# 64-row products in every head group, and one maximum read for two visible key blocks

## The chip, the cores and the metric

The kernel runs on the 8 cores of one Trainium2 chip, one program per core and nothing exchanged between them. The metric is device microseconds of the slowest core. Cores 0 to 3 take the first sequence of the batch, cores 4 to 7 the second; a core owns every fourth quarter of each 128-row tile as its queries and computes the keys and values of its whole sequence.

## What is computed

Input x is 2 x 2048 x 256. Three layers follow each other: a mixture of eight experts whose gate must exceed 0.5, causal attention with 16 heads of size 16, and the same experts again.

```python
x = x + 0.5 * ffn(layernorm(x))
x = x + attn(layernorm(x))
x = x + 0.5 * ffn(layernorm(x))

# attn: q, k = gelu(concat(plain, rope(rotated))), heads of 16
scores = einsum('bhqd,bhkd->bhqk', q, k) / sqrt(16)
scores = where(causal, -inf, scores)
out = einsum('bhqk,bhkd->bhqd', softmax(scores), v)
# ffn: gates = softmax(x @ Wr.T + br); mask = gates > 0.5
# h = einsum('btc,edc->bted', x, We) + be; return einsum('bted,bte->btd', h, mask)
```

## The kernel before

A core has 512 queries (Q, in QT = 4 tiles `a` of 128) and 2048 keys (4 blocks `c` of 512, BLK). The heads form G = 4 groups of four (HG); a group has two pairs, and a pair shares one 128-partition tile: head 2p in partitions 0 to 63, head 2p+1 in 64 to 127. The 48 upper rows of each half hold the head's keys or queries split into a rounded part and a rest, since the products read rounded 32-bit values; two more hold the negated maximum, so that the score product subtracts it. The queries lie in `qs0` (groups 0, 1) and `qs1` (groups 2, 3), which have a slot for each head of a pair with zeros in the other head's half. `ROW_GROUPS = (1, 2, 3)` says which groups' score products read 64 rows instead of 128; the maxima of group g do so when g - 1 is in it, so those of groups 2 and 3.

Stages by time in the profiled execution: to 68 us the first experts (a router over all rows, then only the rows that chose an expert are gathered, computed and scattered); to about 125 four blocks of projections, in which 21 of group 0's maximum products are placed; to 145 the stacking of the rotated keys into `ks1` (8 steps of four products, two maxima between each) with fold 0; to about 247 the softmax of the four groups; then the output projection and the last experts.

**Maxima.** The softmax subtracts each query's exact maximum. A step `("max", g, h, a, c)` is one product of a query tile with a key block into one of the banks 4, 5, 7 of PSUM (`SHARED`, used in turn), which VectorE reads into one number per query: `reduce_max` (L1481) where all keys are visible (c < a), an addition of the mask and a maximum in one instruction (L1484) on the diagonal (c = a). A group has 40. A slot number `n` counts the uses of the ring; `slot.before` is the event that frees the bank. `m_fold` (L1538) takes the maximum over the blocks and splits it in two; GpSimd makes the low half (L787), TensorE turns it (`m_turn`, L1207), VectorE copies the row, and a DMA stores it into the queries. Group g + 1's maxima run beside group g's softmax.

**Softmax.** For each unit (a pair of key tiles, nine units in groups 0 to 2, sixteen in group 3) TensorE makes `scores` for pair p = 0 and p = 1 (L1221, mask L1225), ScalarE the exponential of each (L903), and two units later TensorE the product with the values (`pv`, L1238). `o_out` and `o_turn` (L1247, L1556) finish a group.

**Order.** `attention_steps` writes one list that all engines follow, each taking its own steps. A clock per engine in estimated us decides after each score or value step how many maxima are taken (`take`, `fill`). Engines run their queues in order.

**GpSimd** zeroes `qs0` (L674, L676) before it computes the first normalisation's inverse roots (L684, L686), and `qs1` (L778, L780) before fold 0.

## Time and profile before

| | |
|---|---|
| time, median of 3 runs | 302.82 us (300.0 to 319.96) |
| the profiled execution | 300.5 us |
| its span, slowest core (core 0) | 299.0 us; other cores 296.0 to 298.1 |
| TensorE busy | 258.6 us (86%), 1721 products |
| VectorE busy | 190.5 us (64%) |
| ScalarE busy | 144.2 us (48%) |
| GpSimd busy | 64.4 us (22%) |
| maximum reads | L1481 96 x 684 ns, L1484 64 x 685 ns |
| maximum products | L1086 160, 61.5 us |

Products are pipelined, and the ends of products are modelled, so TensorE's busy time says little about how near it is to its rate: the distance from one start to the next says more. A row "PE" is a product, "PEld" the load of its stationary operand. An idle time is given with what ended it.

### The profile page before, as it was taken

The numbers are of one execution on the slowest core, as the hardware profiler recorded it, in microseconds if no ns is written. First come the engines' busy times: TensorE is split into PE (matmuls) and PEld (weight loads), VectorE is DVE, ScalarE is ACT, GpSimd is POOL, SyncE is SP. The second block draws the span as 40 slices with busy tenths as digits, with TensorE's granted clock in tenths as the row PEclk, the third lists the DMA queues.
The fourth block names the chain that finished last, engine by engine and source line by source line (L and its number), as shares of the span: only waits on it lengthen the run. The fifth ranks groups of instructions, "written<-read, shape, count | busy, mean of one in ns | idle before, by whom it ended". The sixth has DMA issues, their size and how long they took to land.

```text
span 299.0 us, 4795 instructions; the slowest of 8 cores (296.0 to 299.0 us)
## 1 busy us (share of the span) xinstructions
PE 258.6 (86%) x1721; PEld 156.0 (52%) x1721; DVE 190.5 (64%) x498; ACT 144.2 (48%) x213; POOL 64.4 (22%) x96
## 2 busy tenths in 40 slices
PE   3779266929899998898999999999999999989995
PEld 1324124713566765476567655554455445666673
DVE  2580595640157779889888899998994012346874
ACT  0045600000768684687665545655558887522100
POOL 9830032140137564670000210000000001001000
PEclk9959969975999999999799999999999999999999
DMA  5999843016302200000410000000000000000000
GB/s 149 196 336 206 193 153 91 0 42 171 112 2 70 71 0 0 2 0 0 98 30 2 1 2 2 0 3 4 0 2 4 0 2 1 2 0 3 18 35 18
DMA packets 13211, 15.14 MB, mean 51 GB/s; under 512 B 1926, under 2 KB 10638, under 8 KB 13168
## 3 DMA queue, kind: packets, MB, share of 16 engines
q1 hardware_dynamic: 12800, 14.00, 18.2%
q0 software_dynamic: 384, 0.80, 0.9%
q8 instruction: 15, 0.25, 0.4%
q14 instruction: 12, 0.10, 0.1%
HBM read 11.70 MB, written 3.80 MB: 52 GB/s over the span
## 4 chain that ended last, share of the span: by engine, by line
PE 71%; DVE 13%; issue 5%; POOL 4%; ACT 3%; DMA 2%; POOLq 0%; DVEq 0%; ACTq 0%
PE psum L1086 12%; PE psum L1238 10%; PE psum L1221 8%; PE psum L1306 7%; PE psum L1003 4%; PE psum L988 3%; DVE pmax L1481 3%; PE psum L1142 2%; PE psum L1128 2%; PE psum L1162 2%; PE psum L1096 2%; PE psum L1097 2%; PE psum L960 2%; DVE unread_max L1484 2%; DMA gxn<-xn_d,idx 2%
## 5 line engine op out<-in xcount | busy, mean ns | idle before, releaser
L903 ACT ACTIVATE prob<-psum 128x1024 f32<-128x1024 f32 (+15 forms) x86 | 70.5, 846 | 41.3 <-PE psum L1225 40.3
L1086 PE MATMUL psum<-ks,qs 128*128 128x512 f32 (+1 forms) x160 | 61.5, 469 | 5.0 <-DVE pmax L1481 2.1
L1481 DVE TENSOR_REDUCE pmax<-psum 128x1 f32<-128x512 f32 x96 | 61.1, 684 | 6.3 <-PE psum L1086 5.9
L1221 PE MATMUL psum<-qs,ks 64*128 64x32 f32 (+24 forms) x256 | 43.4, 331 | 0.9 <-ACT prob L903 0.8
L1484 DVE CUSTOM_DVE_ANT_0 unread_max<-psum,mask_q 128x512 f32<-128x512 f32 x64 | 41.9, 685 | 3.3 <-PE psum L1086 2.8
L1086 PEld LDWEIGHTS psum<-ks,qs 128*128 128x128 f32 (+1 forms) x160 | 26.6, 189 | 21.0 <-issue 8.9
L1238 PE MATMUL psum<-prob,vg 128*17 128x512 f32 (+15 forms) x512 | 37.5, 396 | 0.0
L1221 PEld LDWEIGHTS psum<-qs,ks 64*128 64x128 f32 (+1 forms) x256 | 30.6, 188 | 13.0 <-ACT prob L903 6.6
L960 PE MATMUL psum<-before,ones_b 128*128 128x512 bf16 x50 | 17.3, 522 | 11.0 <-DMA xn_d<-xn,idx 6.4
L1306 PE MATMUL psum<-wet_r,ks 128*128 128x512 f32 x96 | 25.2, 407 | 0.0
L1225 PE MATMUL psum<-mask_right,mask_left 64*128 64x32 bf16 (+3 forms) x172 | 20.6, 194 | 0.0
L787 POOL TENSOR_TENSOR mhl<-nmax,mhl 128x16 f32<-128x16 f32 x4 | 0.9, 223 | 90.6 <-DVE mhl L1541 90.6
L1306 PEld LDWEIGHTS psum<-wet_r,ks 128*128 128x128 f32 x96 | 17.3, 189 | 4.5 <-issue 0.9
L1238 PEld LDWEIGHTS psum<-prob,vg 128*17 128x17 f32 x512 | 10.6, 96 | 14.7 <-issue 12.7
L960 PEld LDWEIGHTS psum<-before,ones_b 128*128 128x128 bf16 x50 | 6.1, 127 | 20.9 <-issue 14.4
L1508 DVE TENSOR_TENSOR vg<-psum,bv_s 128x256 f32<-128x256 f32 x16 | 6.0, 419 | 15.8 <-PE psum L1142 15.8
L1225 PEld LDWEIGHTS psum<-mask_right,mask_left 64*128 64x128 bf16 (+1 forms) x172 | 10.2, 95 | 5.4 <-issue 2.1
L684 POOL TENSOR_TENSOR rstd<-mean_var,eps_s 128x4 f32<-128x4 f32 (+1 forms) x8 | 1.8, 227 | 45.1 <-DVE mean_var L1577 42.0
L756 POOL TENSOR_TENSOR qs<-gel_q,qs 16x512 fp32r<-16x512 f32 x8 | 10.2, 1280 | 5.8 <-ACT qs L892 5.2
L1003 PE MATMUL psum<-wet_r,xh_a 128*128 128x512 f32 x32 | 10.5, 408 | 0.4 <-DVE xl_a L1390 0.4
L1331 DVE BATCH_NORM_STATS2 stats<-xs 128x6 f32<-128x256 f32 x16 | 5.6, 413 | 7.2 <-POOL sel L663 4.6
L1371 DVE SCALAR_TENSOR_TENSOR x_own<-psum,half_mask,x_own 128x256 f32<-128x256 f32 x16 | 7.7, 482 | 3.2 <-PE psum L1306 3.2
(200 smaller groups left out, 393.4 us busy)
## 6 DMA issues: line engine op xcount, KB each, us to landing
xs<-x_dram SPq DMA_DIRECT2D x4, 512.0 KB, 7.9
wet_s<-wet_dram SPq DMA_DIRECT2D x4, 512.0 KB, 14.5
xn_d<-xs SPq DMA_DIRECT2D x4, 512.0 KB, 10.1
xs<-xn_d SPq DMA_DIRECT2D x4, 512.0 KB, 7.1
cos_s<-cos_t_dram SPq DMA_DIRECT2D x4, 256.0 KB, 3.2
sin_s<-sin_t_dram SPq DMA_DIRECT2D x4, 256.0 KB, 3.9
x_d<-x_dram SPq DMA_DIRECT2D x1, 512.0 KB, 12.4
x_own<-x_d SPq DMA_DIRECT2D x4, 128.0 KB, 4.6
```

Of the source, the lines that this page charges most:

```text
L756: pool.tensor_tensor(query, gel_q[rows, :, :], query.bitcast(F32), ALU.subtract).then_inc(bs["query"], 1)
L903: act.activation(prob[:, prob_slot(g, i), 2 * p:2 * p + 2, 0:unit.width], psum[:, 2 * p:2 * p + 2, 0:unit.width], ACT.Exp, scale=SCALE).th ...
L960: pe.matmul(psum[:, 7, :], ones_b[:, :], before[:, :].unsqueeze(1).to_broadcast([P, TPB, P]), start=True, stop=True)
L988: last = pe.matmul(psum[0:NE, 4 + n % 2, :], wrt_s[:, k, :], xnT_of(n)[:, k, :], start=(k == 0), stop=(k == KT - 1))
L1003: last = pe.matmul(psum[:, q % RING, :], x_of(u, x, k), wet_r[:, w, k, c * BLK:(c + 1) * BLK], start=(n == 0), stop=(n == 3 * KT - 1))
L1086: pe.matmul(psum[:, slot.bank, :], qpair(g, h // 2)[rows, h % 2, a * P:(a + 1) * P], kpair(g, h // 2)[rows, c * BLK:(c + 1) * BLK], start= ...
L1221: pe.matmul(psum[:, 2 * p + x, at:at + Q - OWN * j], kpair(g, p)[rows, j * P:(j + 1) * P], qpair(g, p)[rows, x, OWN * j:Q], start=(at == 0 ...
L1225: last = pe.matmul(first_columns(psum[:, 2 * p + x, :], unit), mask_left[rows, :], mask_right[rows, :].unsqueeze(1).to_broadcast([rows.sto ...
L1238: last = pe.matmul(psum[h * VW:h * VW + VC, 6, OWN * j:Q], vg[:, j, g * HG + h, :], prob[:, prob_slot(g, i), h, at:at + Q - OWN * j], star ...
L1306: last = pe.matmul(psum[:, q % RING_OWN, :], (xh_e, xl_e)[x][:, k, a * P:(a + 1) * P], wet_r[:, w, k, c * BLK:(c + 1) * BLK], start=(n == ...
L1481: dve.reduce_max(best, psum[:, slot.bank, :], AX_X).then_inc(c_read, 1)
L1484: dve.tensor_tensor_reduce(out=unread_max[:, slot.n % 2, :], in0=psum[:, slot.bank, :], in1=mask_q[:, :], scale=1.0, scalar=LOWEST, op0=AL ...
```

## The change

1. Every score and maximum product reads the 64 rows of its head (`head_rows`). `qs0` and `qs1` lose the slot per head: a pair's queries lie once, in 128 partitions. ScalarE's two half copies become one (L892, L918), GpSimd's four memsets go.
2. In groups 1 to 3, for query tiles 2 and 3 (`JOINED`), blocks 0 and 1 are both wholly visible. A step `excess` makes q k0 - q k1 in one bank from two accumulated products, with `negative_keys`, a negated copy of block 1's keys, as one of them. ScalarE copies its positive part to SBUF (`copied`, 4 places). The maximum step of block 1 then adds this to q k1 and takes the maximum, which is that of both blocks; block 0 has no step of its own. A group has 32 reads and 8 excesses. The blocks are taken from the diagonal down.
3. GpSimd makes the negated keys: those of groups 1 and 2 before the steps of the list, those of group 3 after fold 1.
4. The planner's costs are new (a read 0.7, an excess 0.4 on TensorE and 0.6 on ScalarE). The conditional branch of the first experts uses the semaphores of the other units; `att` and `x_own` lie behind `qs1` now.

```diff
-ROW_GROUPS = (1, 2, 3)
+JOINED = (2, 3)
+COPIES = 4
...
+def joined_max_steps(g):
+
+    steps = []
+    for a in range(QT):
+        for p in range(PAIRS):
+            heads = range(2 * p, 2 * p + 2)
+            if a in JOINED:
+                steps += [("excess", g, h, a, 1) for h in heads]
+            steps += [("max", g, h, a, c) for c in range(a, 0 if a in JOINED else -1, -1) for h in heads]
+    return steps
...
-        later += max_steps(g, range(QT)) + [("m_fold", g)]
+        later += joined_max_steps(g) + [("m_fold", g)]
...
+        elif step[0] == "excess":
+            clock["pe"] += 0.4
+            clock["act"] = max(clock["act"], clock["pe"]) + 0.6
+            if later[0][0] == "excess":
+                take()
         else:
-            clock["pe"] += 0.22
-            clock["dve"] = max(clock["dve"], clock["pe"]) + 0.56
+            clock["pe"] += 0.2
+            clock["dve"] = max(clock["dve"], clock["pe"]) + 0.7
...
+            if e[0] == "excess":
                 bank = banks[slot % len(banks)]
-                numbered.append((*e, Slot(slot, bank, filled.get(bank))))
-                slot += 1
-                filled[bank] = ("read", slot)
+                numbered.append((*e, Slot(slot, bank, filled.get(bank), copy_read.get(copies - COPIES, 0), copies)))
+                held[e[1:5]] = copies
+                slot, copies = slot + 1, copies + 1
+                filled[bank] = ("copied", copies)
+            elif e[0] in ("max", "m_turn", "o_turn"):
+                bank = banks[slot % len(banks)]
+                copy = held.pop(e[1:5], None) if e[0] == "max" else None
+                numbered.append((*e, Slot(slot, bank, filled.get(bank), reads, copy)))
+                slot, reads = slot + 1, reads + 1
+                if copy is not None:
+                    copy_read[copy] = reads
+                filled[bank] = ("read", reads)
...
-        qs0 = sb("qs0", [P, G, 2, Q], F32R)
+        qs0 = sb("qs0", [P, G, Q], F32R)
...
+            copied = sbd("copied", [P, COPIES, BLK])
+            negative_keys = sbd("negative_keys", [P, 2, PAIRS, BLK], F32R)
...
-            pool.memset(qs0[HALF:P, :, 0, :].bitcast(F32), 0.0).then_inc(s_zero, 1)
-            pool.wait_ge(s_zero, 1)
-            pool.memset(qs0[0:HALF, :, 1, :].bitcast(F32), 0.0).then_inc(s_zero, 1)
-            pool.wait_ge(s_zero, 2)
             pool.memset(vg[:, :, :, HD:VC], 1.0).then_inc(s_vpad, 1)
...
-            pool.memset(qs1[HALF:P, :, 0, :].bitcast(F32), 0.0).then_inc(s_zero, 1)
-            pool.wait_ge(s_zero, 3)
-            pool.memset(qs1[0:HALF, :, 1, :].bitcast(F32), 0.0).then_inc(s_zero, 1)
-            pool.wait_ge(s_zero, 4)
+            def negate(g):
+
+                for p in range(PAIRS):
+                    pool.tensor_scalar(negative_keys[:, g % 2, p, :], kpair(g, p)[:, BLK:2 * BLK].bitcast(F32), -1.0, None,
+                                       ALU.mult).then_inc(c_negative, 1)
+
+            negate(1)
+            pool.wait_ge(bs["stacked"], 2 * STACKS)
+            negate(2)
...
                     if g == 1:
+                        negate(3)
...
-                for x in range(2):
-                    half = slice(HALF * x, HALF * (x + 1))
-                    act.copy(qs0[half, :, x, n * OWN_BLK:(n + 1) * OWN_BLK], gel_q[half, :, :]).then_inc(bs["high_q"], 1)
+                act.copy(qs0[:, :, n * OWN_BLK:(n + 1) * OWN_BLK], gel_q[:, :, :]).then_inc(bs["high_q"], 1)
...
+                elif e[0] == "excess":
+                    slot = e[5]
+                    act.wait_ge(c_slot, slot.n + 1)
+                    after(act, c_read, slot.read)
+                    act.activation(copied[:, slot.copy % COPIES, :], psum[:, slot.bank, :], ACT.Relu).then_inc(c_copied, 1)
...
-                    for x in range(2):
-                        half = slice(HALF * x, HALF * (x + 1))
-                        act.copy(qs1[half, pairs, x, :], psum[half, pairs, :]).then_inc(bs["stacked"], 1)
+                    act.copy(qs1[:, pairs, :], psum[:, pairs, :]).then_inc(bs["stacked"], 1)
...
-                rows = slice(HALF * (h % 2), HALF * (h % 2 + 1)) if g - 1 in ROW_GROUPS else slice(0, P)
-                pe.matmul(psum[:, slot.bank, :], qpair(g, h // 2)[rows, h % 2, a * P:(a + 1) * P],
+                rows = head_rows(h % 2)
+                pe.matmul(psum[:, slot.bank, :], qpair(g, h // 2)[rows, a * P:(a + 1) * P],
                           kpair(g, h // 2)[rows, c * BLK:(c + 1) * BLK], start=True, stop=True).then_inc(c_slot, 1)
 
+            def excess(e):
+                _, g, h, a, c, slot = e
+                rows, query = head_rows(h % 2), qpair(g, h // 2)
+                pe.wait_ge(c_negative, PAIRS * g)
+                bank_free(slot.before)
+                pe.matmul(psum[:, slot.bank, :], query[rows, a * P:(a + 1) * P], negative_keys[rows, g % 2, h // 2, :],
+                          start=True, stop=False)
+                pe.matmul(psum[:, slot.bank, :], query[rows, a * P:(a + 1) * P], kpair(g, h // 2)[rows, 0:BLK],
+                          start=False, stop=True).then_inc(c_slot, 1)
...
-                            rows = slice(HALF * x, HALF * (x + 1)) if g in ROW_GROUPS else slice(0, P)
+                            rows = head_rows(x)
                             pe.matmul(psum[:, 2 * p + x, at:at + Q - OWN * j], kpair(g, p)[rows, j * P:(j + 1) * P],
-                                      qpair(g, p)[rows, x, OWN * j:Q], start=(at == 0), stop=False, skip_group_check=True)
+                                      qpair(g, p)[rows, OWN * j:Q], start=(at == 0), stop=False, skip_group_check=True)
...
+                if slot.copy is not None:
+                    dve.wait_ge(c_copied, slot.copy + 1)
+                    above = copied[:, slot.copy % COPIES, :]
+                    dve.tensor_tensor_reduce(out=above, in0=psum[:, slot.bank, :], in1=above, scale=1.0, scalar=LOWEST,
+                                             op0=ALU.add, op1=ALU.max, accum_out=best).then_inc(c_read, 1)
+                elif c < a:
...
+                        first = 1 if g and a in JOINED else 0
+                        dve.tensor_reduce(nmax[:, g % 2, :, a], pmax[:, g % 2, :, a, first:a + 1], AX_X,
                                           ALU.max, negate=True).then_inc(c_fold, 1)
```

GpSimd's queue at the start of the program, up to the first inverse roots (L684 before, L714 after). Before:

```order
L663 MEMSET sel 128x1
L671 AFFINE_SELECT selects<-selects 128x4x16 x12
L674 MEMSET qs0 64x4x512
L676 MEMSET qs0 64x4x512
L678 MEMSET vg 128x256
L684 TENSOR_TENSOR rstd<-mean_var,eps_s 128x4
```

After:

```order
L697 MEMSET sel 128x1
L705 AFFINE_SELECT selects<-selects 128x4x16 x12
L708 MEMSET vg 128x256
L714 TENSOR_TENSOR rstd<-mean_var,eps_s 128x4
L716 TENSOR_TENSOR rstd<-rstd,neg_half 128x4
```

The two memsets of `qs0` between the selections and the inverse root are gone.

GpSimd's queue from the last roped rows to the low half of the folds (`mhl`, L787 before, L820 after). Before:

```order
L763 TENSOR_TENSOR ks1<-gel_r,ks1 128x512
L763 TENSOR_TENSOR part_q<-gel_r,part_q 128x128
L778 MEMSET qs1 64x4x512
L780 MEMSET qs1 64x4x512
L787 TENSOR_TENSOR mhl<-nmax,mhl 128x2x2x4 x2
L792 TENSOR_TENSOR x_own<-x_own,bo_s 128x256 x4
```

After:

```order
L793 TENSOR_TENSOR ks1<-gel_r,ks1 128x512
L793 TENSOR_TENSOR part_q<-gel_r,part_q 128x128
L809 TENSOR_SCALAR negative_keys<-ks0 128x512 x2
L809 TENSOR_SCALAR negative_keys<-ks1 128x512 x2
L820 TENSOR_TENSOR mhl<-nmax,mhl 128x2x2x4 x2
L809 TENSOR_SCALAR negative_keys<-ks1 128x512 x2
```

The two memsets of `qs1` are replaced by four negations, of which the second two read `ks1`, which the stacking loop fills.

TensorE's queue where group 1's softmax begins: scores `psum<-qs0,ks0`, masks, values `psum<-prob,vg`, and the maxima of group 2, `psum<-ks1,qs1`. Before:

```order
L1086 MATMUL psum<-ks1,qs1 128x512 x2
L1221 MATMUL psum<-qs0,ks0 128x512 x2
L1225 MATMUL psum<-mask_right,mask_left 128x32 x2
L1086 MATMUL psum<-ks1,qs1 128x512 x2
L1221 MATMUL psum<-qs0,ks0 128x480 x2
L1221 MATMUL psum<-qs0,ks0 128x32 x2
L1225 MATMUL psum<-mask_right,mask_left 128x2x32 x2
L1086 MATMUL psum<-ks1,qs1 128x512
L1238 MATMUL psum<-prob,vg 17x256 x4
L1086 MATMUL psum<-ks1,qs1 128x512 x2
L1221 MATMUL psum<-qs0,ks0 128x480 x2
L1221 MATMUL psum<-qs0,ks0 128x32 x2
```

After:

```order
L1265 MATMUL psum<-qs0,ks0 128x512 x2
L1269 MATMUL psum<-mask_right,mask_left 128x32 x2
L1127 MATMUL psum<-negative_keys,qs1 128x512
L1129 MATMUL psum<-ks1,qs1 128x512
L1127 MATMUL psum<-negative_keys,qs1 128x512
L1129 MATMUL psum<-ks1,qs1 128x512
L1119 MATMUL psum<-ks1,qs1 128x512 x2
L1282 MATMUL psum<-prob,vg 17x288 x4
L1282 MATMUL psum<-prob,vg 17x224 x4
L1119 MATMUL psum<-ks1,qs1 128x512 x2
L1265 MATMUL psum<-qs0,ks0 128x512 x2
L1269 MATMUL psum<-mask_right,mask_left 128x32 x2
```

Each pair of heads now has four products of an excess ahead of its maxima, and the same number of maxima after them.

ScalarE's queue from the last query copy (`qs1`) into the softmax; `prob` is an exponential, `copied` the positive part. Before:

```order
L911 ACTIVATE ks1<-psum,cols_s 128x2x512 x8
L918 CAST qs1<-psum 64x2x512 x4
L903 ACT_TABLE_LOAD
L903 ACTIVATE prob<-psum 128x1024 x16
L903 ACTIVATE prob<-psum 128x2x256 x2
L903 ACTIVATE prob<-psum 128x1024 x3
L924 COPY osb<-psum 128x512
```

After:

```order
L947 ACTIVATE ks1<-psum,cols_s 128x2x512 x8
L952 CAST qs1<-psum 128x1024 x2
L934 ACT_TABLE_LOAD
L934 ACTIVATE prob<-psum 128x1024
L940 ACTIVATE copied<-psum 128x512 x2
L934 ACTIVATE prob<-psum 128x1024 x3
L940 ACTIVATE copied<-psum 128x512 x2
L934 ACTIVATE prob<-psum 128x1024
L940 ACTIVATE copied<-psum 128x512 x2
L934 ACTIVATE prob<-psum 128x1024 x3
L940 ACTIVATE copied<-psum 128x512 x2
L934 ACTIVATE prob<-psum 128x1024 x8
```

The copies of the positive part stand in pairs behind an exponential.

## Rows read from the trace of the kernel before

**Rows 1.** The page, part 4: the chain that ended last, shares by engine.
```profile
PE 71%; DVE 13%; issue 5%; POOL 4%; ACT 3%; DMA 2%; POOLq 0%; DVEq 0%; ACTq 0%
```
**Rows 2.** Busy times by stage: from:to, length, engine busy (count), TensorE clock, DMA, GB/s.
```profile
144.00:170.00 26.00, 25.79 (x189) 17.91 (x189) 21.61 (x52) 15.09 (x15) 0.07 (x1) 0.93 0.16 37
186.00:201.00 15.00, 14.21 (x145) 8.22 (x143) 13.98 (x36) 8.81 (x9) 0.22 (x1) 1.00 0.00 1
```
**Rows 3.** Instructions in order of time: start, us, engine, line, operation, [idle before, releaser].
```profile
193.47 3.08 DVE L1481 TENSOR_REDUCE pmax<-psum 128x1 f32<-128x512 f32 x5 [0.24 <-PE psum L1086]
...
196.83 0.69 DVE L1484 CUSTOM_DVE_ANT_0 unread_max<-psum,mask_q 128x512 f32<-128x512 f32 x1 [0.27 <-PE psum L1086]
...
197.11 1.94 ACT L903 ACTIVATE prob<-psum 128x1024 f32<-128x1024 f32 x2 [0.98 <-PE psum L1225]
```
**Rows 4.** The same view: first scores of group 0, of group 1, of group 2's unit 5.
```profile
145.40 1.05 PE L1221 MATMUL psum<-qs,ks 128*128 128x512 f32 x2
...
176.79 0.72 PE L1221 MATMUL psum<-qs,ks 64*128 64x512 f32 x2
...
226.81 0.50 PE L1221 MATMUL psum<-qs,ks 64*128 64x320 f32 x4
```
**Rows 5.** The same view, TensorE: group 0's products with 128 rows, group 1's with 64.
```profile
153.76 0.71 PE L1221 MATMUL psum<-qs,ks 128*128 128x448 f32 x4
154.31 0.23 PE L1225 MATMUL psum<-mask_right,mask_left 128*128 128x64 bf16 x2
...
195.31 1.06 PE L1238 MATMUL psum<-prob,vg 128*17 128x416 f32 x16
196.30 0.50 PE L1086 MATMUL psum<-ks,qs 64*128 64x512 f32 x2
196.63 0.40 PE L1221 MATMUL psum<-qs,ks 64*128 64x352 f32 x4
196.86 0.21 PE L1225 MATMUL psum<-mask_right,mask_left 64*128 64x64 bf16 x2
```
**Rows 6.** Groups of instructions by line and shape, ScalarE.
```profile
L924 ACT COPY osb<-psum 128x512 f32<-128x512 f32 x3 | 1.8, 585 | 0.0
```
**Rows 7.** In order of time, TensorE: 128-row neighbours, then a change of shape.
```profile
129.86 0.62 PE L1086 MATMUL psum<-ks,qs 128*128 128x512 f32 x2
130.32 0.40 PE L1096 MATMUL psum<-ks,selects 128*128 128x512 f32 x1
...
175.87 0.50 PE L1086 MATMUL psum<-ks,qs 64*128 64x512 f32 x2
176.30 0.50 PE L1221 MATMUL psum<-qs,ks 128*128 128x256 f32 x2
...
194.91 0.47 PE L1086 MATMUL psum<-ks,qs 64*128 64x512 f32 x1
```
**Rows 8.** The same view, ScalarE: the last copy of the stacking loop.
```profile
137.04 1.12 ACT L911 ACTIVATE ks<-psum,cols_s 128x1024 fp32r<-128x1024 f32 x1 [0.28 <-PE psum L1097]
```
**Rows 9.** The same view, the first normalisation; then the last block's transfer.
```profile
5.91 0.36 DVE L1335 BATCH_NORM_AGGREGATE mean_var<-stats 128x2 f32<-128x6 f32 x4
...
8.96 1.80 POOL L676 MEMSET qs<- 64x2048 f32 x1
...
11.24 0.21 POOL L684 TENSOR_TENSOR rstd<-mean_var,eps_s 128x4 f32<-128x4 f32 x1
...
12.60 1.38 DVE L1324 TENSOR_SCALAR xs<-xs,mean_var,rstd 128x256 f32<-128x256 f32 x4 [2.06 <-POOL rstd L686]
...
xs<-x_dram SPq DMA_DIRECT2D x1, 512.0 KB, 12.0
```
**Rows 10.** Busy times by stage: the router's first four products, at half clock.
```profile
18.90:22.30 3.40, 3.40 (x4) 0.27 (x2) 2.18 (x7) 1.01 (x1) 1.02 (x1) 0.50 1.11 355
```
**Rows 11.** GpSimd: the difference of fold 0 in time; a subtraction's group.
```profile
139.35 0.22 POOL L787 TENSOR_TENSOR mhl<-nmax,mhl 128x16 f32<-128x16 f32 x1 [6.22 <-DVE mhl L1541]
...
L744 POOL TENSOR_TENSOR part<-gel_k,part 128x512 fp32r<-128x512 f32 x4 | 5.1, 1270 | 17.4 <-ACT part L883 17.4
```

124 lines of the change are left out of this document (61 added, 63 removed).

## The prediction

> **What bounds the kernel now.** I read the chain that ended last first: TensorE holds 71% of it, VectorE 13% [rows 1]. A share of the whole hides who is late in a stage, so next come busy times by stage [rows 2]. From 186 to 201 VectorE is busy 93%; from 144 to 170, in group 0's softmax, it has 83% and TensorE all of it, at a mean clock of 0.93. So the maxima have two bounds, and I measure their pieces. Back to back, maximum reads start every 0.615 us: five take 3.08 us. Exponentials take 0.92 us apiece (two in 1.94, the last of them 1.02) [rows 3].
>
> A budget of the long stretch, from the first scores (145.40) to those of group 2, unit 5 (226.81), 81.4 us [rows 4]. Slots 52 to 164 lie in it: 109 maximum reads and four turns; three reads are in hand at its start. VectorE's work is 112 x 0.615 = 68.9, and 4.3 for three folds (0.55 each), two maximum turns (0.67) and two output turns (0.65): 73.2 us. Up to 176.79, group 1's first scores, it is 40 reads, a fold and a turn, 25.8 us of work in 31.4; from there 69 reads and the other extras, 45.5 us in 50.0. So of the 8 us without work most lie in group 0, where 128-row products make TensorE late.
>
> **The change, part by part.** *Fewer reads.* Each (group, query tile 2 or 3, head) of groups 1 to 3 loses one read, 24 in all. 85 + 3 reads remain in the stretch: 54.1 + 4.3 = 58.4 us.
>
> *The bubble of a pair.* The order puts two excesses and then two maxima (E E M M) through three banks. VectorE has at most three unread banks ahead of them. The excesses take the first two that come free, so the first M can only use the third, freed by the last read in hand. VectorE then idles from there to the new result: 0.53 us from the product's start (196.30) to the read (196.83) [rows 3, 5] and about 0.1 for the release, 0.65 us; 12 times 7.8 us. A product of exponentials and values (0.99 us, 195.31 to 196.30, [rows 5]) follows four of the pairs directly, with two reads in hand (1.23) against 0.99 + 0.53 and a slot's issue: 0.6 us each; it follows five after one more read, 0.25 each: 3.6 us. The second M needs the bank that ScalarE copies. The nearest price is a 128x512 copy, 0.585 us [rows 6]. Two products (0.23 + 0.53 us to the result), the copy and a release free the bank 1.45 us after the excess began. Counted from the same moment, VectorE ends its reads in hand at 1.2, the bubble at 1.85 and the first M at 2.45, so the second M's product must start by 1.9: the copy is hidden while ScalarE is idle, and up to an exponential (1.02) late where not. ScalarE's total, 43 x 0.92 + 24 x 0.5 + 1.2 = 53 us, is no bound by itself. The order rows show no table load between exponentials and copies: none is charged.
>
> *64-row products in group 0.* Four score products took 0.55 us (153.76 to 154.31) with 128 rows, 0.23 (196.63 to 196.86) with 64; a pair of maxima 0.46 (129.86 to 130.32) against 0.33 (196.30 to 196.63) [rows 5, 7]. A unit of group 0 becomes 0.98 + 2 x 0.31 (masks included) + 4.5 x 0.17 = 2.4 us of TensorE, under VectorE's. I leave 1.0 us for the low clock at its start. Up to group 2's last fold that is 58.4 + 7.8 + 3.6 + 1.0 = 70.8 us; unit 4's scores precede its end by 1.6. The maxima now end a unit earlier, so one unit paced by exponentials, 2.1 us, is added to come to unit 5: 71.3. Of the 4.5 us without work after group 0 I let 2.0 stay, for excesses that meet an exponential: 73.3. **Stretch: 81.4 - 73.3 = -8.1**, bounds -13 (no second bubble, nothing left over) to -2 (half an exponential late in each pair, 6 us).
>
> *64-row maxima of group 0 among 128-row products.* Here the trace speaks against the change. In the stacking loop all products have 128 rows and cost 0.23 each: with the one ahead, a pair is 0.69 us. Where the shape changes, a 512-column product holds the next 0.40 (194.91 to 195.31), and a 64-row pair holds a 128-row product 0.43 (175.87 to 176.30) [rows 5, 7]: 0.83. That is +0.15 per pair. TensorE paces the stacking loop, since ScalarE waits 0.28 for it each time [rows 8]: 8 x 0.15 = +1.2 us. In the four blocks are eight such runs of maxima, of which two have four or more products and lose nothing: +0.9. **+2.1**, bounds -2.4 (pairs overlap as in group 1, 21 x 0.115) to +3.0. The Trainium skill, TensorEngine Tiling (Array Packing), section Tiling Modes, says that a change of tiling mode drains TensorE; the trace agrees with its 0.40 and 0.43 us. That page's Theoretical Speedup, up to twice for 64 rows, taken alone would make this term -2.4 and the sum 4.5 us less.
>
> *GpSimd's zeroing goes at the start.* rstd (11.24) stood behind two memsets of 1.8 us; the statistics were ready at 6.27 [rows 9]. Without the memsets it starts at 7.6 and ends at 8.95. VectorE, busy with block 1 to 10.53, then normalises at 10.55 instead of 12.60: 2.05 us. The last block lands 12.0 us after its issue at 3.3, at 15.3; its statistics ran at 16.75, so at least 1.4 us stays for it. All of it is on the chain up to the router. TensorE's clock is 0.50 from 18.9 to 22.3 after its gap, and the four products there take 3.4 us, half of it extra [rows 10]. The gap gets shorter, so some may come back. **-2.1**, bounds -3.7 to -1.0 (a transfer late).
>
> *GpSimd's negation before the fold.* Four of six negations are queued before the low half of fold 0, and two of them wait for the last stacking copy, which ends at 138.16 (137.04 + 1.12); the fold's difference ran at 139.35 [rows 8, 11]. A negation is not in the trace: 1.27 us for a 128x512 subtraction [rows 11] is my upper bound, half of it the lower. Two are 2.54, so the difference comes at 140.75, 1.4 us late; I take it, as the nearest row. Behind it on TensorE are the turn and all maxima after it, then the store of the row and the first scores. **+1.4**, bounds 0 to 1.6. The last two, for group 3, have 20 us of cover. The shorter query copies of ScalarE lie beside the other engines' work: nothing; were that cover gone, they would give 0.6 us a block.
>
> Sum, against the profiled execution's own 300.5 us: 300.5 - 8.1 + 2.1 - 2.1 + 1.4 = **293.8**. That execution is close to the fastest of the three runs (300.0) and 0.8% under their median. The tail from group 3's unit 3 on is issued in the same order.
>
> **Rivals.** *Bubbles refill.* If the second bubbles and the leftovers vanish and TensorE keeps its clock in the head: 293.8 - 3.6 - 2.0 - 1.6 = 286.6. For it: VectorE had 91% with four or five reads a unit. Against: three banks, two of them without work for it.
> *Copies behind exponentials*, the other side. In each of the 12 pairs both copies stand behind an exponential that has just begun; the second M waits, TensorE in order behind it holds the next scores, and ScalarE then starves. At 1.0 us per pair, +12: 305.8. It decides from 6.7 / 12 = 0.56 us per pair. For it: exponential, two copies, exponential are adjacent on ScalarE. Against: an excess can start only as reads in hand end, 0.7 and 1.3 us after the scores, and its result comes 0.76 later, when their exponential (0.5 to 1.5 us after them) is nearly over.
> *Group 0 gives nothing*: its pairs overlap less while banks come singly, and the low clock lasts: +5, 298.8.
>
> **Chances.** Forecast 0.52 (290 to 297), refilled bubbles 0.18 (284 to 290), group 0 gives nothing 0.18 (297 to 301), blocked copies 0.12 (301 to 307). Range 286 to 301: it leaves out half of the second and the last, 0.2. A measurement of this kernel can tell about 2%, 6 us, from no change. The limit is 294.5 from 300.5 and 296.8 from the median, so two thirds of the forecast's chance and the refilled case are faster, 0.53; only the tail of the last is slower, 0.06; 0.41 within.
>
> **What would show it.** VectorE: 136 maximum reads, idle near 0.65 us before the first M of a pair, first scores to group 2's unit 5 near 73 us. ScalarE: 24 copies near 0.6 us. TensorE: a stacking period of 1.55, not 1.40 us. GpSimd: the first rstd at 7.6, and fold 0's difference 2.6 us after the last stacking copy. The forecast is wrong if copies wait a full exponential, if VectorE's idle per pair is over 1.2 us, or if the head gives nothing.

## The result, and the profile of the changed kernel

| | before | changed |
|---|---|---|
| median of the runs (lowest to highest), us | 302.2 (300.0 to 320.0) | 311.0 (308.9 to 311.7) |
| ratio to before, 95% interval | | 1.029 [1.024, 1.034] |
| profiled execution, slowest core, us | 299.0 | 309.2 |
| the same, mean of the eight cores | 297.2 | 304.8 |

The change makes the kernel 2.9% slower: 311.0 us where 293.8 was forecast, outside the range of 286 to 301. The run of 320.0 us is of a slower state that some executions fall into, and ratios leave such runs out.

The page of the changed kernel: the chain's shares by engine, which answer to [rows 1], and three of its groups.

```profile
PE 72%; DVE 9%; DMA 6%; ACT 5%; issue 5%; POOL 1%; SPq 1%; DVEq 0%; ACTq 0%; POOLq 0%
...
L1119 PE MATMUL psum<-ks,qs 64*128 64x512 f32 x136 | 51.5, 520 | 5.8 <-ACT copied L940 2.6
L1533 DVE CUSTOM_DVE_ANT_0 unread_max<-psum,mask_q 128x512 f32<-128x512 f32 x64 | 42.1, 687 | 13.8 <-PE psum L1119 13.6
...
L1527 DVE CUSTOM_DVE_ANT_0 copied<-psum,copied 128x512 f32<-128x512 f32 x24 | 15.9, 687 | 6.2 <-PE psum L1119 6.2
```

The 136 reads are there (64 + 48 + 24), and VectorE works less. But it now stands idle for 13.8 us ahead of its masked reads alone, always for a product of TensorE, and TensorE in turn waits for `copied`, ScalarE's copies. The busy times by stage say when, to set beside [rows 2]: columns as there, the first and third stage the same, the second the first half of group 0's softmax.

```profile
144.00:170.00 26.00, 24.07 (x114) 13.93 (x115) 15.88 (x42) 13.38 (x16) 0.56 (x2) 0.61 0.14 37
150.00:168.00 18.00, 17.54 (x82) 10.30 (x86) 11.59 (x30) 10.30 (x13) 0.00 (x0) 0.53 0.20 52
186.00:201.00 15.00, 13.79 (x115) 6.95 (x114) 10.58 (x32) 9.47 (x14) 0.00 (x0) 1.00 0.00 1
```

Two losses show. VectorE's share from 186 to 201 falls from 93 to 71% at full clock, so a stage that nothing disturbs has lost its pace. And in group 0 TensorE's granted clock is 0.61 from 144 to 170, where it was 0.93 in [rows 2]; from 150 to 168 it is 0.53, so nearly all of that is the lower level of 1.2 GHz. A third stands at the fold. ScalarE's last stacking copy, GpSimd's negations and its difference of fold 0, then the turn on TensorE, in order of time (beside [rows 8, 11]):

```profile
140.23 1.12 ACT L947 ACTIVATE ks<-psum,cols_s 128x1024 fp32r<-128x1024 f32 x1 [0.45 <-PE psum L1140]
...
141.43 2.94 POOL L809 TENSOR_SCALAR negative_keys<-ks 128x512 fp32r<-128x512 f32 x2 [7.61 <-ACT ks L947]
144.34 0.22 POOL L820 TENSOR_TENSOR mhl<-nmax,mhl 128x16 f32<-128x16 f32 x1
...
144.62 1.02 PE L1251 MATMUL psum<-ident,mhl 128*8 128x128 f32 x4 [2.10 <-POOL mhl L820]
```

Two negations take 2.94 us, the fold's difference waits behind them, and TensorE idles 2.10 us. The stretch of [rows 4] ends with scores of width 320, which are unit 6's (512 - 6 x 32) and not unit 5's as the prediction called them; between the same two places it is now:

```profile
151.20 1.11 PE L1265 MATMUL psum<-qs,ks 64*128 64x512 f32 x2
...
236.01 0.48 PE L1265 MATMUL psum<-qs,ks 64*128 64x320 f32 x4
```

84.8 us, after 81.4 before and 73.3 forecast. The stretch is 3.4 us longer and begins 5.8 us later.

**One table for all runs.** For each profiled execution I take the starts of the exponentials on every core. The columns are the first one (how long the head took), then the distances to group 1's, 2's and 3's first exponential (one group's softmax each), all as means of the eight cores; then the time at half clock (the lower level, 1.2 GHz) that the trace records from 140 to 175 us, the mean again. Groups 1 and 2 repeat to 0.1 us from core to core, save in e1 and e9; the head spreads by 2 to 12 us over cores, and its mean lies between 148.8 and 150.1 in the five kernels whose head is the changed one's. A ratio is to the kernel before in the same batch of runs. Medians of different batches compare less well: the kernel before itself took 302.2, 301.9 and 302.1 us in three batches and 300.6 in that of e13 to e15.

| kernel | median | ratio [interval] | head | group 0 | group 1 | group 2 | half clock |
|---|---|---|---|---|---|---|---|
| before | 302.2 | | 145.1 | 30.5 | 30.7 | 25.4 | 1.3 |
| changed | 311.0 | 1.029 [1.024, 1.034] | 149.5 | 30.4 | 32.9 | 25.5 | 17.5 |
| e2 64 rows everywhere, no more | 303.2 | 1.007 [1.003, 1.012] | 148.4 | 29.0 | 30.7 | 25.4 | 9.0 |
| e3 64 rows from group 0's scores on | 300.1 | 0.994 [0.990, 0.998] | 145.9 | 29.1 | 30.7 | 25.4 | 9.8 |
| e8 e3, zeroing later | 300.7 | 0.995 [0.992, 0.999] | 145.9 | 28.9 | 30.7 | 25.4 | 8.5 |
| e6 changed, not joined | 303.5 | 1.002 [0.998, 1.007] | 147.1 | 29.1 | 30.7 | 25.4 | 9.0 |
| e1 changed, negation behind the fold | 307.3 | 1.020 [1.011, 1.029] | 146.6 | 31.1 | 33.5 | 25.5 | 14.1 |
| e5 changed, spare products | 308.8 | 1.024 [1.016, 1.033] | 148.7 | 30.2 | 32.9 | 25.5 | 10.7 |
| e7 changed, E M E M | 312.3 | 1.035 [1.028, 1.041] | 150.1 | 30.7 | 34.5 | 23.6 | 18.3 |
| e9 changed, copied twice | 335.2 | 1.112 [1.103, 1.120] | 148.8 | 37.8 | 42.1 | 33.1 | 25.7 |
| e13 changed, no copies | 301.6 | 1.000 [0.996, 1.005] | 149.1 | 28.4 | 29.7 | 23.6 | 14.9 |
| e14 e13, no differences | 294.5 | 0.973 [0.967, 0.980] | 149.1 | 25.4 | 26.3 | 21.7 | 12.9 |
| e10 changed, differences spaced | 309.0 | 1.022 [1.017, 1.026] | 151.9 | 27.8 | 32.2 | 25.1 | 14.6 |
| e11 e10 and e1 | 305.1 | 1.009 [1.006, 1.012] | 149.2 | 27.9 | 32.2 | 25.2 | 9.8 |
| e12 e11, 128-row head | 303.0 | 1.004 [1.001, 1.007] | 147.7 | 27.8 | 32.2 | 25.1 | 9.8 |
| e15 e12, groups 1 and 3 joined | 301.4 | 1.001 [0.998, 1.004] | 143.7 | 32.0 | 29.5 | 25.1 | 10.2 |

Of the 7.6 us by which the cores' mean grew, 4.4 lie in the head, 2.2 in group 1, 0.9 behind the last exponential (38.8 to 39.7), the rest in small pieces. The 0.9 stays unexplained.

### The profile page after: what moved, and what is told of

It is laid out like the page before. It is cut to its first block, busy times and chain, and to the rows that moved or that the text cites. A ratio compares the mean times of both kernels' runs of the same rounds, so it can differ in the third digit from the quotient of the medians.

```text
span 309.2 us, 4920 instructions; the slowest of 8 cores (301.6 to 309.2 us)
## 1 busy us (share of the span) xinstructions
PE 267.5 (86%) x1745; PEld 153.1 (49%) x1745; DVE 178.1 (58%) x498; ACT 150.4 (49%) x231; POOL 65.8 (21%) x98
## 4 chain that ended last, share of the span: by engine, by line
PE 72%; DVE 9%; DMA 6%; ACT 5%; issue 5%; POOL 1%; SPq 1%; DVEq 0%; ACTq 0%; POOLq 0%
PE psum L1282 10%; PE psum L1119 10%; PE psum L1350 7%; PE psum L1265 7%; PE psum L1037 4%; PE psum L1139 3%; PE psum L1184 3%; PE psum L1140 3%; PE psum L1022 3%; PE psum L1204 2%; PE psum L1170 2%; DMA xs<-x_dram 2%; PE psum L1127 2%; ACT prob L934 2%; DMA xs<-xn_d 2%
## 5 line engine op out<-in xcount | busy, mean ns | idle before, releaser
L934 ACT ACTIVATE prob<-psum 128x1024 f32<-128x1024 f32 (+15 forms) x86 | 69.1, 846 | 32.0 <-PE psum L1269 31.8
L1119 PE MATMUL psum<-ks,qs 64*128 64x512 f32 x136 | 51.5, 520 | 5.8 <-ACT copied L940 2.6
L1533 DVE CUSTOM_DVE_ANT_0 unread_max<-psum,mask_q 128x512 f32<-128x512 f32 x64 | 42.1, 687 | 13.8 <-PE psum L1119 13.6
L1265 PE MATMUL psum<-qs,ks 64*128 64x32 f32 (+15 forms) x256 | 41.5, 347 | 1.3 <-ACT prob L934 1.0
L1119 PEld LDWEIGHTS psum<-ks,qs 64*128 64x128 f32 x136 | 20.6, 201 | 28.9 <-issue 15.7
L1530 DVE TENSOR_REDUCE pmax<-psum 128x1 f32<-128x512 f32 x48 | 31.3, 686 | 5.6 <-PE psum L1119 5.5
L1265 PEld LDWEIGHTS psum<-qs,ks 64*128 64x128 f32 x256 | 27.3, 199 | 12.3 <-ACT prob L934 7.6
L1350 PE MATMUL psum<-wet_r,ks 128*128 128x512 f32 x96 | 26.3, 421 | 0.0
L1269 PE MATMUL psum<-mask_right,mask_left 64*128 64x32 bf16 (+1 forms) x172 | 21.7, 198 | 0.0
L1527 DVE CUSTOM_DVE_ANT_0 copied<-psum,copied 128x512 f32<-128x512 f32 x24 | 15.9, 687 | 6.2 <-PE psum L1119 6.2
L820 POOL TENSOR_TENSOR mhl<-nmax,mhl 128x16 f32<-128x16 f32 x4 | 0.9, 222 | 82.7 <-DVE mhl L1591 82.7
L1282 PEld LDWEIGHTS psum<-prob,vg 128*17 128x17 f32 x512 | 10.7, 97 | 14.2 <-issue 11.9
L940 ACT ACTIVATE copied<-psum 128x512 f32<-128x512 f32 x24 | 13.1, 601 | 2.7 <-PE psum L1129 2.7
L1269 PEld LDWEIGHTS psum<-mask_right,mask_left 64*128 64x128 bf16 x172 | 10.7, 96 | 5.2 <-issue 1.4
L714 POOL TENSOR_TENSOR rstd<-mean_var,eps_s 128x4 f32<-128x4 f32 (+1 forms) x8 | 1.9, 234 | 50.7 <-DVE mean_var L1627 46.0
L786 POOL TENSOR_TENSOR qs<-gel_q,qs 16x512 fp32r<-16x512 f32 x8 | 10.2, 1275 | 6.9 <-ACT qs L923 6.4
```

Of the source, the lines that this page charges most:

```text
L934: act.activation(prob[:, prob_slot(g, i), 2 * p:2 * p + 2, 0:unit.width], psum[:, 2 * p:2 * p + 2, 0:unit.width], ACT.Exp, scale=SCALE).th ...
L940: act.activation(copied[:, slot.copy % COPIES, :], psum[:, slot.bank, :], ACT.Relu).then_inc(c_copied, 1)
L1119: pe.matmul(psum[:, slot.bank, :], qpair(g, h // 2)[rows, a * P:(a + 1) * P], kpair(g, h // 2)[rows, c * BLK:(c + 1) * BLK], start=True, s ...
L1265: pe.matmul(psum[:, 2 * p + x, at:at + Q - OWN * j], kpair(g, p)[rows, j * P:(j + 1) * P], qpair(g, p)[rows, OWN * j:Q], start=(at == 0), ...
L1269: last = pe.matmul(first_columns(psum[:, 2 * p + x, :], unit), mask_left[rows, :], mask_right[rows, :].unsqueeze(1).to_broadcast([HALF, le ...
L1282: last = pe.matmul(psum[h * VW:h * VW + VC, 6, OWN * j:Q], vg[:, j, g * HG + h, :], prob[:, prob_slot(g, i), h, at:at + Q - OWN * j], star ...
```

## Experiments

**What is the head's loss, what the clock's?** Theory A: the gap at the fold drops the clock. B: the 64-row products keep it down. C: the joined pairs cost. First the gap, taken away at GpSimd (e1), then filled on TensorE (e5).

```
-            negate(2)                        # ahead of the fold's loop (e1)
                     if g == 0:
+                        pool.wait_ge(bs["stacked"], 2 * STACKS)
+                        negate(2)
```

> The changed kernel, with GpSimd's two negations of group 2's keys moved behind fold 0's difference. In the changed kernel that difference stands 2.99 us behind the last stacking copy (141.35 to 144.34), TensorE idles 2.10 us ahead of the maximum's turn, and its granted clock is 0.50 for 17 us from then on. Theory A, the gap lets the clock fall: without it the half clock goes or shrinks to the 3 us of the kernel before; the difference comes 2.9 us earlier, and some 6 us of the 8.4 lost between fold 0 and group 0's first product with values come back: 311 becomes about 302. Theory B, the 64-row products themselves hold the clock down: the gap's 2.9 us come back and no more, 308, and the clock is still 0.50 for over 10 us. Theory C, the joined pairs are what costs: 308 as well, with the clock as in B or not.

```
                     bank_free(slot.before)
+                    if g == 0:
+                        for _ in range(10):
+                            pe.matmul(psum[:, slot.bank, :], qpair(0, 0)[:, 0:P], kpair(0, 0)[:, 0:BLK], ...)
                     pe.wait_ge(c_lo, g + 1)
```

> The changed kernel, with ten spare 128-row products (about 2.3 us at full clock) put ahead of the turn of group 0's maxima, where TensorE idles 2.10 us. Nothing else moves; the products' result is overwritten. Theory A (the gap lets the clock fall): clock 1.00 from 145 on, the turn at about 144.8, total about 304 instead of 311. Theory B (64-row products hold it down): the clock falls a little later all the same, and the total stays at 309 to 312. Theory C (the pairs cost): total within 2 us of 311 even if the clock stays up.

e1 took 307.3: 3.7 us less, 2.9 of them at the first exponential. The difference now precedes the negations:

```profile
142.57 0.22 POOL L818 TENSOR_TENSOR mhl<-nmax,mhl 128x16 f32<-128x16 f32 x1 [10.29 <-DVE mhl L1592]
142.75 2.95 POOL L809 TENSOR_SCALAR negative_keys<-ks 128x512 fp32r<-128x512 f32 x2
```

The half clock stayed, 10 to 17 us a core, so A's 302 did not come; B's and C's 308 did. The run also prices the half clock. The part that counts is the one inside group 0's softmax: in e1 cores 0, 1, 6 and 7 had 16.1 to 16.7 us of it there and took 31.9 to 32.4 us for group 0, the other four had 10.2 to 11.4 us and took 30.0 to 30.1. In the changed kernel cores 0 and 1 had 15.6 and took 31.7, the other six 10.2 to 10.9 and took 29.8 to 30.0. Both give some 0.3 us for each us at half clock. e5 closed the gap on TensorE; the half clock is 10.7 us instead of 17.5, and the total fell by 2.2 us, but group 0 by 0.2 only, since most of what went had stood ahead of the first exponential.

A is true in part at most. With the joined order the half clock is 17.5 us behind the gap of 2.10 us, 14.1 in e1, whose core 0 idles 0.86 us there, and 10.7 behind spare products; without joining it is 9.0 at the same 0.86 us (e6, below). So the gap is not alone in it, and nothing here says what of the joined order adds to it.

```profile
141.98 2.60 PE L1253 MATMUL psum<-ks,qs 128*128 128x512 f32 x10 [0.77 <-DVE pmax L1538]
144.42 0.60 PE L1256 MATMUL psum<-ident,mhl 128*8 128x128 f32 x4
```

**64 rows alone**, on the kernel before: everywhere (e2), and only from group 0's scores on (e3).

```
-ROW_GROUPS = (1, 2, 3)
+ROW_GROUPS = (0, 1, 2, 3)                    # e2 and e3
-    rows = ... if g - 1 in ROW_GROUPS else slice(0, P)
+    rows = ... if g in ROW_GROUPS else slice(0, P)          # e2 only: group 0's maxima too
```

> The kernel before, with 64-row products everywhere and nothing else of the change: no joined blocks, no negations, the zeroing at the start stays. Theory A (gap at the fold): that gap is the 0.86 us of before, so the half clock lasts 3 us at most; by the prediction's own terms +2.1 in the head and some -2 in group 0, so about 300 to 303 against 302. Theory B (64-row products hold the clock down): half clock for over 10 us from about 142 on, and 306 to 309. Theory C (pairs cost): as A, 300 to 303, stretch from the first scores to group 2's unit 5 no longer than 81.4.

> The kernel before, with 64-row products for group 0's scores and group 1's maxima, but 128 rows still for group 0's maxima, so that the head (the four blocks and the stacking loop) is as before up to fold 0. Theory A: clock as before, and group 0's stretch is 2 to 4 us shorter: 298 to 300. Theory B in the form that the head's products decide: as A. Theory B in the form that group 0's own 64-row products decide: half clock for over 10 us after 145, 304 to 308. Theory C: 298 to 300.

e3 gives 1.4 us in group 0 and gives back 0.8 ahead of it, 0.6% in all; e2 is 2.5 us later at the first exponential than e3, and only the rows of group 0's maxima differ between them. A cleaner measure is the distance on TensorE from block 0's turn (the first `psum<-ident,xs` of the projections) to fold 0's turn (`psum<-ident,mhl`), which leaves out the experts' spread: 66.4 us before and in e3 (66.3 to 66.5 over the cores), 69.4 in e2 (68.4 to 71.0). So the 64-row maxima cost 3.0 us there. The half clock is there in both (0.90 for e3's core 0 over this stretch, 0.95 before, 0.71 in the changed kernel; the last number but two is the clock):

```profile
140.00:175.00 35.00, 32.78 (x264) 17.70 (x264) 31.43 (x77) 21.00 (x22) 2.98 (x5) 0.90 0.12 29
```

B holds for the clock: 9 us at half clock come with 64-row products where the kernel before had 1.3. It does not hold for the time: group 0 is faster all the same, and e2 and e3 took 303.2 and 300.1 where B had 304 to 309. e3 is the best complete version tried. Its interval, like that of e8 below, ends just below 1, so the gain of 0.5 to 0.6% is small but seen twice.

**The start.** On e3, the zeroing moved behind the first normalisation's root:

```
-            pool.memset(qs0[HALF:P, :, 0, :].bitcast(F32), 0.0).then_inc(s_zero, 1)     # and its pair
             router_pool(ra, NBLK)
+            pool.wait_ge(ra["rstd"], NBLK)
+            pool.memset(qs0[HALF:P, :, 0, :].bitcast(F32), 0.0).then_inc(s_zero, 1)     # and its pair
```

> The kernel before with 64 rows from group 0's scores on (the head in 128 rows, as in the run that took 300.1) and with the zeroing of the queries' halves moved behind the first normalisation, where GpSimd waits for nothing that others need. The prediction's start term: the first rstd at 7.6 instead of 11.24 us, 2.1 us off the chain: 298. Rival, the transfers of the start or the half clock in the experts take it back: 299.5 to 300.5.

The first root came at 7.5 us on six cores and by 8.7 on all, and the head took 145.9 us, as without the move: nothing gained, 300.7 us. The first normalisation then ran at 9.5 to 11.8 us, where it had been 12.6 on every core of e3; VectorE waits for the transfer of block 1 ahead of it (3.09 us on core 0). The experts' products began 1.5 us earlier (46.2 after 47.7 us, means), and block 0's turn came no earlier at all (73.3 after 73.2). The gain is lost inside the experts, as the rival had it.

**The joining**, undone (e6: `max_steps`, old costs, nothing negated), then taken apart by leaving out ScalarE's copies (e13) and TensorE's differences too (e14). These two leave the first block out of 24 maxima, so they are measures and no versions to use.

```
-        later += joined_max_steps(g) + [("m_fold", g)]
+        later += max_steps(g, range(QT)) + [("m_fold", g)]                              # e6
-                    act.activation(copied[:, ...], psum[:, slot.bank, :], ACT.Relu).then_inc(c_copied, 1)   # e13, e14
-                    excess(e)                                                            # e14
```

> The changed kernel without its joining: 64-row products, one query copy and the shorter start stay; every block's maximum is read by itself in the old order and with the old planner's costs, and nothing is negated or copied. Theory C (the joined pairs cost): group 0's and group 1's softmax (first exponential to first exponential of the next group) go back from 30 to 32 and 32.9 us to 29.0 and 30.7, as in the run with 64 rows everywhere; with the negation's 2.9 us and about 1.5 to 2 us from the start, 311 becomes 300 to 302. Theory B (64-row products and the clock they leave behind are the loss): half clock for 17 us again and 307 to 309. Prediction's own terms (joining saves 8): 316 or more.

> The changed kernel with TensorE's differences but without ScalarE's copies: the joined read adds a tile of zeros, and a difference's bank is free as soon as it is written. This leaves the first block out of 24 maxima, and the exponent's scale is made 16 times smaller to keep it finite. If ScalarE's copies are the loss: group 1's 32.9 us falls to 27 to 29, the sum of the stretches of groups 0 to 2 from 88.8 to 79 to 81 (8 below the 85.2 without joining, as the prediction's term had it), total about 302. If TensorE's further products set the pace: group 1 stays at 30.5 or above and the sum at 84 or above.

> The same without the differences too: 24 maximum reads are gone and nothing stands in their place (first block out of 24 maxima, exponent's scale 16 times smaller). It is the most that joining could give. If reads by VectorE bind, as the prediction had it: sum of groups 0 to 2 from 85.2 to 75 to 79. If TensorE binds beside them, the 16 reads saved in groups 0 and 1 give less than half of their 9.8 us: sum 81 to 84. Against the run with differences and no copies it gives the price of 24 differences on TensorE: 24 times 0.33 if TensorE is full, near nothing if it waits for banks anyway.

e6 gave group 0 and group 1 their 29.1 and 30.7 us back, as theory C had it, at 303.5 us. The sum of groups 0 to 2 is 85.2 us without joining (e6), 73.4 with the 24 reads merely gone (e14, under both of its forecasts), 81.7 with the differences (e13, between its two), 88.8 in the changed kernel. So the 24 reads, with their products and in the new order, are worth 11.7 us (24 x 0.615 would be 14.8); 24 differences cost 8.2, or 0.34 each; 24 copies cost 7.1, or 0.30 each. 11.7 - 8.2 - 7.1 = -3.6. The half clock has a small share: 8.2, 9.7 and 11.8 us of it lie inside group 0 in e14, e13 and the changed kernel; at 0.3 us each that is some 0.5 us of the 8.2 and 0.6 of the 7.1.

Where the 8.2 us stand shows in VectorE's waits ahead of masked reads in group 1 (total us, times, longest): e14, e13, the changed kernel. The last line is TensorE's wait for copies there.

```profile
DVE unread_max L1525 <- PE psum L1113: 0.8, 2, 0.5
...
DVE unread_max L1529 <- PE psum L1115: 3.7, 6, 0.7
...
DVE unread_max L1533 <- PE psum L1119: 4.5, 9, 0.7
...
PE psum L1119 <- ACT copied L940: 1.5, 3, 0.6
```

As means over the cores, idle ahead of masked reads in group 1 is 0.5 us in e14 and 3.7 in e13: 3.2 of the 3.4 us by which e13's group 1 is longer. That is the bubble which the prediction priced. Whether the wait for the third bank or TensorE's own time makes it is not separated here: by the profile TensorE is busy nearly throughout in both, and VectorE less in e13, which comes first below (columns as in [rows 2]):

```profile
177.00:206.00 29.00, 28.83 (x301) 16.11 (x295) 24.59 (x70) 17.68 (x20) 1.54 (x3) 1.00 0.01 3
...
177.00:206.00 29.00, 28.30 (x304) 15.33 (x300) 26.73 (x79) 19.03 (x22) 0.22 (x1) 1.00 0.01 3
```

**Is it the banks' order or ScalarE's queue?** A pair as E M E M instead of E E M M (e7), and every copy made twice (e9).

```
-                steps += [("excess", g, h, a, 1) for h in heads]
+                for h in heads:
+                    steps += [("excess", g, h, a, 1), ("max", g, h, a, a)]              # e7
+                    act.activation(copied[:, ...], psum[:, slot.bank, :], ACT.Relu).then_inc(c_twice, 1)    # e9
+                    act.wait_ge(c_twice, slot.copy + 1)
```

> The changed kernel with each pair's order E E M M (two differences, then two masked maxima, then two joined ones) made E M E M, then the joined ones. Each first M can now take the bank that the second-last read in hand frees. If the three banks' order makes the loss: VectorE's idle of 0.65 us before the first M goes, so do the 0.17 to 0.5 us before the second; some 0.9 us for each of the eight pairs in the stretches of groups 0 and 1, group 1's 32.9 us become 30 to 31, total 311 becomes 305 to 307. Rival, ScalarE's copies behind exponentials set the pace: the first copies start no earlier, group 1 stays above 32 us and the total above 309.

> The changed kernel in which ScalarE writes every positive part twice, one after the other: 24 times 0.5 to 0.7 us more of ScalarE, 8 of them in each of the stretches of groups 0 to 2. If the copies are on the path that sets the pace of a pair, groups 0 and 1 each take up to 4 to 5 us more (eight copies of 0.6) and the total is 316 to 320. If they are hidden beside VectorE's and TensorE's work, the total stays within 2 us of 311 and group 1 at 33.

e7 gained nothing (group 1 34.5, group 2 23.6: work moved from one to the other), so with the copies in place this other order of the banks frees nothing. e9 cost 24.2 us, more than its forecast of 5 to 9: a whole microsecond per extra copy, though the second copy starts only 0.63 us behind the first (189.32 to 189.95 below). Both copies of a pair stand behind an exponential, and everything behind them slips. The 24.2 us hold the price of more half clock too, 29 us of it from 175 to 250, where the other kernels but e1 and e14 have none.

```profile
188.40 1.02 ACT L935 ACTIVATE prob<-psum 128x1024 f32<-128x1024 f32 x1 [1.22 <-PE psum L1272]
189.32 0.59 ACT L941 ACTIVATE copied<-psum 128x512 f32<-128x512 f32 x1
189.95 0.60 ACT L943 ACTIVATE copied<-psum 128x512 f32<-128x512 f32 x1
190.44 0.59 ACT L941 ACTIVATE copied<-psum 128x512 f32<-128x512 f32 x1
191.06 0.60 ACT L943 ACTIVATE copied<-psum 128x512 f32<-128x512 f32 x1
191.56 1.02 ACT L935 ACTIVATE prob<-psum 128x1024 f32<-128x1024 f32 x1
```

The same chain in the changed kernel, one pair of group 1, in order of time. The first difference is done at about 198.0, but its copy starts at 198.78, behind the exponentials. So the second masked product starts 0.97 us behind the first, 0.50 of it idle for a copy, and the next scores stand behind it. ScalarE then has nothing for 1.85 us. That idle is not the copies' mark, since the same pair in e13, which has none, shows 1.87 us; their mark is that the next scores come 4.88 us behind the pair's first ones here and 3.91 in e13.

```profile
196.95 1.94 ACT L934 ACTIVATE prob<-psum 128x1024 f32<-128x1024 f32 x2 [1.67 <-PE psum L1269]
...
197.32 0.46 PE L1127 MATMUL psum<-negative_keys,qs 64*128 64x512 f32 x1
...
197.63 0.39 PE L1129 MATMUL psum<-ks,qs 64*128 64x512 f32 x1
...
197.95 0.47 PE L1127 MATMUL psum<-negative_keys,qs 64*128 64x512 f32 x1
...
198.26 0.38 PE L1129 MATMUL psum<-ks,qs 64*128 64x512 f32 x1
...
198.56 0.47 PE L1119 MATMUL psum<-ks,qs 64*128 64x512 f32 x1
198.78 1.09 ACT L940 ACTIVATE copied<-psum 128x512 f32<-128x512 f32 x2
199.06 0.69 DVE L1533 CUSTOM_DVE_ANT_0 unread_max<-psum,mask_q 128x512 f32<-128x512 f32 x1 [0.65 <-PE psum L1119]
...
199.53 0.46 PE L1119 MATMUL psum<-ks,qs 64*128 64x512 f32 x1 [0.50 <-ACT copied L940]
...
201.72 1.94 ACT L934 ACTIVATE prob<-psum 128x1024 f32<-128x1024 f32 x2 [1.85 <-PE psum L1269]
```

**Can order hide the copies?** Each difference at least three reads ahead of its joined read and two from the next one (e10), that with the late negation (e11), that with 128-row maxima in the head (e12), and at last joining for groups 1 and 3 alone, the first difference behind the first scores (e15).

```
+    ahead, at = {}, len(steps) + 1
+    for t in range(len(steps) - 1, -1, -1):
+        if steps[t][3] in JOINED and steps[t][4] == 1:
+            at = min(t - 3, at - 2)
+            ahead[at] = ("excess", *steps[t][1:4], 1)                                   # e10 to e12
+JOINED_GROUPS = (1, 3)                                                                  # e15
```

> The changed kernel with the differences drawn ahead: each stands at least three maxima before its own joined one and two maxima from the next difference, so that each copy has two reads' time (1.2 us) before its bank is asked for. If the copies behind exponentials hold TensorE's queue and with it the next scores: group 1's stretch 32.9 falls to 28 to 30.5 us, group 0's 30.4 to 28 to 30, and the total from 311 to 302 to 306. Rival, ScalarE has no room for 8 copies a group wherever they stand (each pushes exponentials by its 0.54 us): group 1 stays above 32, total 309 to 311.

> The same order of differences, and the negations of group 2's keys behind fold 0's difference. If both effects add: 3 to 4 us under the run with the order alone, 299 to 302. Rival, the half clock that comes with group 0's start eats it as in the run with the late negation alone: 1.5 us under it, 302 to 305.

> The same as the run before this, and group 0's maxima in 128 rows again (the queries of groups 0 and 1 with zeroed halves, zeroing behind the first normalisation), negated keys of one group at a time, two of the four copies in a tile that is free until the tail. The head term: 64 rows everywhere stood 2.5 us behind 64 rows from group 0's scores on, at the first exponential; so 2.5 us under the run before this one, 296 to 300. If joined reads then still save nothing, it is at the 300 of the kernel with 64 rows from group 0's scores on.

> 128-row maxima in the head, zeroing behind the first normalisation, 64-row products from group 0's scores on, and joined maxima for groups 1 and 3 alone, each difference three maxima ahead of its joined read and the first of them behind the first scores, so that ScalarE loads its exponential table before its first copy. Stretches by the runs so far: 27.8 for group 0 (29.0 without joining), 30.7 for group 1, 25.1 for group 2; first exponential as in the kernel with 64 rows from group 0's scores on, which took 300.1 to 300.7. So 1.5 us under it, about 299, if the pieces add; 300 to 302 if the first copies again push the first exponential back.

Spacing takes the sum of groups 0 to 2 from 88.8 to 85.1, no more than where it stands without joining. Group 1 stays at 32.2, which the rival of e10 had (above 32, and 309.0 us in all); what holds it there was not taken apart. e11 and e12 came out at 305.1 and 303.0, above what was hoped for of both. And the first difference, now ahead of the first scores, puts a copy ahead of ScalarE's load of the exponential's table, which had been hidden while it waited. e8, then e12, both on core 3:

```profile
141.60 1.28 ACT L904 ACT_TABLE_LOAD   x1
```
```profile
146.00 0.60 ACT L956 ACTIVATE copied<-psum 128x512 f32<-128x512 f32 x1 [3.91 <-PE psum L1146]
146.62 1.28 ACT L950 ACT_TABLE_LOAD   x1
```

Both heads reach fold 0's turn alike (66.4 us from block 0's turn); from there to the first exponential e12 takes 8.2 us and e8 6.2. The load's 1.28 and the copy's 0.60 make up nearly all of that difference, and with it the 1.8 us by which e12's head (147.7) is behind e8's (145.9). The Trainium skill, ScalarE activation tables: per-element evaluation and per-set limits, section What a function is on this engine, puts two functions of different sets one load of 1283 ns apart; the trace agrees with its 1.28 us. e15, which also takes one step less ahead of the first scores, mended this (5.4 us), but group 0 took 32.0: head and group 0 together are 175.7 us in e15, 175.5 in e12, 174.9 in e8. At 301.4, in the range of its rival, and by its ratio (1.001) it is level with before and behind e3 (0.994). No joined version was found that beats the unjoined one.

## Why the prediction was wrong

**The joining.** This is where the prediction failed, in two steps. Its terms, beside what e6, e14, e13 and the changed kernel measured from group 0's first exponential to group 3's (the forecast's stretch is nearly the same):

| us | forecast | measured |
|---|---|---|
| 24 reads gone (14.8), and with them VectorE's 4.5 without work | -19.3 | -11.7 |
| the differences on the ring: 7.8 + 3.6, and a unit's exchange of 0.5 | +11.9 | +8.2 |
| the copies, the 2.0 left "for excesses that meet an exponential" | +2.0 | +7.1 |
| together | -5.4 | +3.6 |

The first step that failed is the path: VectorE alone was taken as what paces groups 1 and 2, so every read was to give its whole 0.615 us and the idle time to go as well. But [rows 2] has TensorE busy 14.21 us of the same 15 in which VectorE was busy 13.98, and the prediction, which names two bounds, worked out TensorE's time for group 0 alone. With the 24 reads simply gone (e14) 11.7 us came of 19.3. The second is the overlap: *"the copy is hidden while ScalarE is idle, and up to an exponential (1.02) late where not"*. The copies cost 0.30 us each, 7.1 in all. The bubble itself was priced rightly in kind, 0.65 us at 199.06 as worked out, and its terms were too high by 3.7 us in sum, which hid part of the other two. The rival *copies behind exponentials* named the second step, with 0.12; its turning point of 0.56 us per pair compares with 7.1 / 12 = 0.59 measured. Its argument against itself (copies arrive when the exponential is nearly over) is what the pair at 196.95 contradicts: ScalarE had two exponentials in hand, not one.

**64 rows in group 0's softmax.** The rest of the -8.1, -2.7, was to come from here. Right in kind, half the size: 30.5 to 29.1 us. But *"I leave 1.0 us for the low clock at its start"* failed: the half clock lasts 9 us with 64-row products, 17.5 with the gap and the joining added. Inside group 0 it is 0.8 us before, 8.5 in e3 and 11.8 in the changed kernel; at 0.3 us per us the increase is worth some 2.3 and 3.3 us, an estimate.

**64-row maxima in the head**, +2.1: +3.0 up to fold 0's turn (e2 against e3), at the top bound; right in kind and too small. The stacking period went to 1.55 to 1.57 us as forecast (137.11, 138.66, 140.23 are starts of its copies).

**The start**, -2.1: the root at 7.51 and, on this core, the normalisation 2.2 us earlier came as worked out (beside [rows 9]), and the gain reached the experts, which began 2.5 us earlier (44.4 after 46.9, means of the cores).

```profile
7.51 0.20 POOL L714 TENSOR_TENSOR rstd<-mean_var,eps_s 128x4 f32<-128x4 f32 x1
...
10.36 1.35 DVE L1368 TENSOR_SCALAR xs<-xs,mean_var,rstd 128x256 f32<-128x256 f32 x4
```

Block 0's turn came 1.5 us earlier (71.0 after 72.5, means). Between e3 and e8 it gave nothing. *"All of it is on the chain up to the router"* stopped too early: part went back in the experts, where 18 products took 5.97 us for 4.49, at a granted clock of 0.72, which had been 1.00 there before. On the slowest cores, block 0's turn was 1.3 us earlier:

```profile
72.33 1.09 PE L1107 MATMUL psum<-ident,xs 128*128 128x128 f32 x8 [1.54 <-DMA xs<-xn_d]
```
```profile
73.66 1.04 PE L1073 MATMUL psum<-ident,xs 128*128 128x128 f32 x8
```

**The negation before the fold**, +1.4 with a top of 1.6: 2.8 us up to the first exponential (1.7 to fold 0's turn, 1.1 behind it), 3.7 in e1's median. The place was right, the price too low: a negation takes 1.47 us, more than the 1.27 of the subtraction taken as its upper bound, and the difference came 2.99 us behind the last stacking copy, where 2.6 was forecast and 1.19 had been before.

**The tail** was given nothing, as its order is the same; group 3 and what follows took 1.1 us more. The cause is open.

Sum of what was measured, against the cores' mean: head -1.5 (start), +3.0 (64 rows), +2.8 (negation); groups 0 to 2 -1.4 (64 rows) and +3.6 (joining); tail and group 3 +1.1: 7.6 of 7.6.
